# A graph layer in groups of four tiles: the last group divided into two groups of two

### What does this kernel compute?

```python
Wh = h @ W
Whc = Wh.reshape(B, C, 64, Fd)
e = leaky(squeeze(Whc @ a), 0.2)
blocks = adj.reshape(B, C, 64, C, 64)[:, idx, :, idx, :]       # diagonal blocks
scores = softmax(blocks * e[..., :, None], axis=-1)
out = einsum('bcij,bcjf->bcif', scores, Whc)
y = leaky(out @ W1 + b1, 0.01)
y = leaky(y @ W2 + b2, 0.01)
y = y @ W3 + b3
z = y + out
z = (z - mean(z)) / sqrt(var(z) + 1e-5) * ln_g + ln_b
...
x = layernorm(x + z)                                           # no gain, no bias
```

### Which lines change?

The last group of four tiles becomes two groups of two, so there are 33 groups. Every instruction takes the number of tiles of its group. A two-tile group has one half instead of two, and one tile of its last normalisation on GpSimd and one on ScalarE. Where two neighbouring groups differ in size, the exponential and the three Newton steps that serve both are issued once for each. The order of the stages on each engine stays as it was.

```diff
-GROUPS = B * N // ROWS
+SIZES = [TG] * 31 + [2, 2]
+GROUPS = len(SIZES)
+FIRST_TILE = [sum(SIZES[:g]) for g in range(GROUPS + 1)]
...
+def norms(g):
+
+    if real(g) and real(g - 1) and tiles(g) == tiles(g - 1):
+        return [(slice(0, 2), tiles(g))]
+    return [(slice(k, k + 1), tiles(g - k)) for k in range(2) if real(g - k)]
...
             def store(g):
...
-                    sync.dma_start(rows_of(out_flat, g), o[g % RING][:, :, :]).then_inc(stored[g % RING], 16)
+                    sync.dma_start(rows_of(out_flat, g), o[g % RING][:, 0:tiles(g), :]).then_inc(stored[g % RING], 16)
...
             def normalised(g):
...
-                    for s in range(TG - 1):
+                    for s in range(tiles(g) - 1):
...
             def newton_1(g):
                 if real(g) or real(g - 1):
...
-                    V.scalar_tensor_tensor(pair(half_ps[g % 2])[:, k, :], stat(g, 1)[:, k, :], EPS,
-                                           y0[g % 2][:, k, :], op0=ALU.add, op1=ALU.mult).then_inc(half_made, 1)
+                    for k, n in norms(g):
+                        last = V.scalar_tensor_tensor(pair(half_ps[g % 2])[:, k, 0:n], stat(g, 1)[:, k, 0:n], EPS,
+                                                      y0[g % 2][:, k, 0:n], op0=ALU.add, op1=ALU.mult)
+                    last.then_inc(half_made, 1)
...
             def scaled_z(g, half):
-                if real(g):
+                if real(g) and 2 * half < tiles(g):
...
             def root(g):
...
-                    S.activation(y0[g % 2][:, k, :], lnv[g % 2][:, k, :], ACT.Exp, scale=-0.5).then_inc(y0_made, 1)
+                    for k, n in norms(g):
+                        last = S.activation(y0[g % 2][:, k, 0:n], lnv[g % 2][:, k, 0:n], ACT.Exp, scale=-0.5)
+                    last.then_inc(y0_made, 1)
```

More of the change, by code:

```diff
@@ L8 @@
 ROWS = TG * P
-GROUPS = B * N // ROWS
-GPB = N // ROWS
-BG = ROWS // BLK
+SIZES = [TG] * 31 + [2, 2]
+GROUPS = len(SIZES)
+FIRST_TILE = [sum(SIZES[:g]) for g in range(GROUPS + 1)]
+BPB = N // BLK
 EPS = 1e-5
@@ L19, in real, with tiles @@
     return 0 <= g < GROUPS
+def tiles(g):
+    return SIZES[g]
+def norms(g):
+    if real(g) and real(g - 1) and tiles(g) == tiles(g - 1):
+        return [(slice(0, 2), tiles(g))]
+    return [(slice(k, k + 1), tiles(g - k)) for k in range(2) if real(g - k)]
 def wait(eng, sem, g, per=1):
@@ L28, in wait_half, with wait_halves @@
 def wait_half(eng, sem, g, half):
-    eng.wait_ge(sem, 2 * g + half + 1)
+    if g >= 0:
+        eng.wait_ge(sem, FIRST_TILE[g] // 2 + half + 1)
+def wait_halves(eng, sem, g):
+    if g >= 0:
+        eng.wait_ge(sem, FIRST_TILE[g + 1] // 2)
 def wait_dma(eng, sems, g, dmas=1):
@@ L140, in rows_of, with wide, each_tile @@
         def rows_of(flat, g):
-            return bass.AP(tensor=flat.tensor, offset=g * (ROWS * F), ap=[[F, P], [P * F, TG], [1, F]])
+            return bass.AP(tensor=flat.tensor, offset=FIRST_TILE[g] * P * F, ap=[[F, P], [P * F, tiles(g)], [1, F]])
         def half_rows_of(g, t):
-            return bass.AP(tensor=x_flat.tensor, offset=(g * ROWS + t * (ROWS // 2)) * F,
-                           ap=[[F, BLK], [BLK * F, TG], [1, F]])
+            return bass.AP(tensor=x_flat.tensor, offset=(FIRST_TILE[g] * P + t * tiles(g) * BLK) * F,
+                           ap=[[F, BLK], [BLK * F, tiles(g)], [1, F]])
         def blocks_of(g, t):
             step = BLK * (N + 1)
[L149 to L156, removed]
+            first = 2 * FIRST_TILE[g] + t * tiles(g)
+            return bass.AP(tensor=adj.tensor, offset=(first // BPB) * (N * N) + (first % BPB) * step,
+                           ap=[[N, BLK], [step, tiles(g)], [1, BLK]])
+        def wide(v, size):
+            return v[:, 0:size].rearrange("p (s o) -> p s o", o=1).broadcast_to([P, size, BLK])
+        def each_tile(v, size):
+            return v[:, :].rearrange("p (o f) -> p o f", o=1).broadcast_to([P, size, F])
         column = lambda v: v.rearrange("(p o) -> p o", o=1)
@@ L168, in load_xe @@
                     for t in range(2 if g else 1):
-                        sync.dma_start(xe[g % RING][BLK * t:BLK * t + BLK, :, :],
+                        sync.dma_start(xe[g % RING][BLK * t:BLK * t + BLK, 0:tiles(g), :],
                                        half_rows_of(g, t)).then_inc(xe_loaded[g % RING], 16)
@@ L175, in load_adj @@
                     for t in range(2):
-                        sync.dma_start(at[g % RING][BLK * t:BLK * t + BLK, :, :],
+                        sync.dma_start(at[g % RING][BLK * t:BLK * t + BLK, 0:tiles(g), :],
                                        blocks_of(g, t)).then_inc(adj_loaded[g % RING], 16)
@@ L182, in load_x @@
                     wait(sync, u_made, g - RING)
-                    sync.dma_start(xt[g % RING][:, :, :], rows_of(x_flat, g)).then_inc(x_loaded[g % RING], 16)
+                    sync.dma_start(xt[g % RING][:, 0:tiles(g), :], rows_of(x_flat, g)).then_inc(x_loaded[g % RING], 16)
             def store(g):
@@ L197, in _ @@
             for k in range(RING):
-                sync.wait_ge(stored[k], 16 * (GROUPS // RING))
+                sync.wait_ge(stored[k], 16 * len(range(k, GROUPS, RING)))
         @block.gpsimd
@@ L215, in probabilities @@
                     wait(pool, inv_made, g)
-                    pool.tensor_tensor(prob[g % 2][:, :, :], prob[g % 2][:, :, :],
-                                       wide(pinv[g % 2]), ALU.mult).then_inc(prob_made, 1)
+                    n = tiles(g)
+                    pool.tensor_tensor(prob[g % 2][:, 0:n, :], prob[g % 2][:, 0:n, :],
+                                       wide(pinv[g % 2], n), ALU.mult).then_inc(prob_made, 1)
             def scores(g):
@@ L222, in scores @@
                     wait(pool, e_made, g)
-                    pool.tensor_tensor(score[g % 2][:, :, :], at[g % RING][:, :, :],
-                                       wide(e_lk[g % 2]), ALU.mult).then_inc(scaled, 1)
+                    n = tiles(g)
+                    pool.tensor_tensor(score[g % 2][:, 0:n, :], at[g % RING][:, 0:n, :],
+                                       wide(e_lk[g % 2], n), ALU.mult).then_inc(scaled, 1)
             def shifted_scores(g):
@@ L228, in shifted_scores @@
                     wait(pool, max_made, g)
-                    pool.tensor_tensor(score[g % 2][:, :, :], score[g % 2][:, :, :],
-                                       wide(smax[g % 2]), ALU.subtract).then_inc(shifted, 1)
+                    n = tiles(g)
+                    pool.tensor_tensor(score[g % 2][:, 0:n, :], score[g % 2][:, 0:n, :],
+                                       wide(smax[g % 2], n), ALU.subtract).then_inc(shifted, 1)
             def residual(g):
@@ L234, in residual @@
                     wait_dma(pool, x_loaded, g)
-                    pool.tensor_tensor(u[g % 4][:, :, :], xt[g % RING][:, :, :], each_tile(b_bc),
+                    n = tiles(g)
+                    pool.tensor_tensor(u[g % 4][:, 0:n, :], xt[g % RING][:, 0:n, :], each_tile(b_bc, n),
                                        ALU.add).then_inc(u_made, 1)
@@ L286, in e_sums @@
             def e_sums(g, s):
-                if real(g):
+                if real(g) and s < tiles(g):
                     wait_dma(dve, xe_loaded, g, 2)
@@ L291, in e_sums @@
                                                   accum_out=e_x[g % 2][:, s:s + 1])
-                    if s == TG - 1:
+                    if s == tiles(g) - 1:
                         tile.then_inc(e_summed, 1)
@@ L297, in maxima @@
                     wait(dve, scaled, g)
-                    V.tensor_reduce(smax[g % 2][:, :], score[g % 2][:, :, :], op=ALU.max,
+                    n = tiles(g)
+                    V.tensor_reduce(smax[g % 2][:, 0:n], score[g % 2][:, 0:n, :], op=ALU.max,
                                     axis=AX.X).then_inc(max_made, 1)
@@ L303, in exp_sums @@
                     wait(dve, exp_made, g)
-                    V.tensor_reduce(psum_[g % 2][:, :], prob[g % 2][:, :, :], op=ALU.add,
+                    n = tiles(g)
+                    V.tensor_reduce(psum_[g % 2][:, 0:n], prob[g % 2][:, 0:n, :], op=ALU.add,
                                     axis=AX.X).then_inc(sum_made, 1)
@@ L309, in inverses @@
                     wait(dve, sum_made, g)
-                    V.reciprocal(pinv[g % 2][:, :], psum_[g % 2][:, :]).then_inc(inv_made, 1)
+                    V.reciprocal(pinv[g % 2][:, 0:tiles(g)], psum_[g % 2][:, 0:tiles(g)]).then_inc(inv_made, 1)
             def first_variance(g):
@@ L315, in first_variance @@
                     wait(dve, var1_made, g)
-                    V.tensor_copy(stat(g, 1)[:, 0, :], var1[g % 2][:, :]).then_inc(var1_copied, 1)
+                    V.tensor_copy(stat(g, 1)[:, 0, 0:tiles(g)], var1[g % 2][:, 0:tiles(g)]).then_inc(var1_copied, 1)
             def second_variance(g):
                 if real(g):
-                    wait(dve, mv_made, g, 2)
```

(91 more changed lines are left out.)

### What does the profiler show before the change?

The page is one execution under the profiler, slowest core; times in us unless marked ns, Lnnn a source line. Parts: engine busy times, 40 slices in busy tenths (PEclk is TensorE's granted clock), DMA queues, the critical chain, the costliest instruction groups (busy, mean ns, idle before and its releaser), DMA issues. The chain is left out here.

```text
span 188.4 us, 4529 instructions
## 1 busy us (share of the span) xinstructions
PE 168.9 (90%) x1009; PEld 127.0 (67%) x1009; DVE 163.2 (87%) x1007; ACT 161.4 (86%) x619; POOL 139.7 (74%) x236
## 2 busy tenths in 40 slices
PE   2859899999999999999999999999999999999400
PEld 1345677778777777777877777877777777777200
DVE  1485479999999999999999999999999999877780
ACT  2355799999999999999999999999999999988621
POOL 4233566688888888888988888888888888984633
PEclk9978999999999999999999999999999999999955
DMA  4889996778777657667665666676735111131113
GB/s 109 217 199 213 207 221 174 187 221 217 210 214 196 193 158 208 188 165 192 169 171 168 189 189 186 197 195 186 207 117 167 56 56 36 37 100 61 56 56 111
DMA packets 70075, 30.12 MB, mean 160 GB/s; under 512 B 20000, under 2 KB 70048, under 8 KB 70048
## 3 DMA queue, kind: packets, MB, share of 16 engines
q1 hardware_dynamic: 68480, 29.31, 59.3%
q10 hardware_dynamic: 1568, 0.53, 1.2%
HBM read 21.43 MB, written 8.39 MB: 158 GB/s over the span
## 5 line engine op out<-in xcount | busy, mean ns | idle before, releaser
L243 POOL TENSOR_SCALAR o<-r,rstd,nmr 128x128 f32<-128x128 f32 x96 | 41.9, 452 | 7.8 <-DVE nmr L353 7.7
L614 PEld LDWEIGHTS sx_ps<-pT,x 128*128 128x128 f32 x256 | 34.2, 195 | 15.9 <-issue 15.8
L235 POOL TENSOR_TENSOR u<-x,b_bc 128x512 f32<-128x512 f32 x32 | 40.8, 1276 | 0.0
L229 POOL TENSOR_TENSOR score<-score,smax 128x256 f32<-128x256 f32 x32 | 19.6, 612 | 25.8 <-DVE smax L298 25.8
L639 PE MATMUL z_ps<-W3c,y 128*128 128x128 f32 x256 | 37.0, 288 | 1.7 <-ACT y L515 1.7
L361 DVE SCALAR_TENSOR_TENSOR z_ps<-z_ps,rstd,g_bc 128x128 f32<-128x128 f32 x128 | 36.2, 351 | 0.2
L523 ACT ACTIVATE sq_junk<-z_ps 128x128 f32<-128x128 f32 x128 | 33.6, 276 | 1.9 <-PE z_ps L639 1.6
L614 PE MATMUL sx_ps<-pT,x 128*128 128x128 f32 x256 | 34.7, 280 | 0.5 <-ACT pT L496 0.5
L639 PEld LDWEIGHTS z_ps<-W3c,y 128*128 128x128 f32 x256 | 31.0, 191 | 6.1 <-ACT y L515 1.8
L633 PEld LDWEIGHTS z_ps<-Wc,sx 128*128 128x128 f32 x256 | 33.6, 192 | 1.5 <-issue 0.3
L289 DVE CUSTOM_DVE_ANT_0 e_junk<-xe,own_ps 128x128 f32<-128x128 f32 x128 | 32.9, 280 | 1.1 <-DMA xe<-in_x 1.1
(11 more groups left out here) (65 smaller groups left out, 238.7 us busy)
## 6 DMA issues: line engine op xcount, KB each, us to landing
x<-in_x SPq DMA_DIRECT2D x32, 256.0 KB, 3.2
out<-o SPq DMA_DIRECT2D x32, 256.0 KB, 3.2
xe<-in_x SPq DMA_DIRECT2D x63, 128.0 KB, 3.4
adj<-in_adj SPq DMA_DIRECT2D x64, 64.0 KB, 2.9
W_sb<-in_L_gnn_W ACTq DMA_DIRECT2D x3, 64.0 KB, 3.2
xe<-in_x ACTq DMA_DIRECT2D x1, 128.0 KB, 3.0
W_sb<-in_L_gnn_W SPq DMA_DIRECT2D x1, 64.0 KB, 1.9
b_bc<-in_L_gnn_b ACTq DMA_DIRECT2D x1, 64.0 KB, 4.2
```

Source lines behind the costliest of these rows:

```text
L235: pool.tensor_tensor(u[g % 4][:, :, :], xt[g % RING][:, :, :], each_tile(b_bc), ALU.add).then_inc(u_made, 1)
L243: last = pool.tensor_scalar(o[g % RING][:, s, :], r[g % RING][:, s, :], rstd[(g + 1) % RING][:, 1, s:s + 1], nmr[g % RING][:, s:s + 1], op ...
L614: last = T.matmul(sx_ps[:, s * P:(s + 1) * P], xt[g % RING][:, s, :], pT[g % 2][:, s, :, :].rearrange("p t i -> p (t i)"), start=True, sto ...
```

### How fast was the old version?

| what | value |
|---|---|
| time, median of 3 runs | 190.91 us (190.34 to 191.31) |
| the profiled execution's own time | 190.18 us |
| its span in the profile | 188.4 us |
| TensorE busy | 168.9 us (90%) |
| VectorE busy | 163.2 us (87%) |
| ScalarE busy | 161.4 us (86%) |
| GpSimd busy | 139.7 us (74%) |
| mean granted clock of TensorE | 0.966 |

### What happened to the run time?

Slower: a run takes 0.69% more time than it did.

| what | before | after |
|---|---|---|
| time, median of 7 runs | 190.4 us (190.32 to 191.31) | 191.73 us (191.33 to 192.65) |
| ratio | | 1.0069, 95% interval 1.0051 to 1.0086 |
| the profiled execution's own time, its span | 190.18, 188.4 us | 191.73, 189.9 us |
| TensorE, VectorE busy | 168.9, 163.2 us | 170.3, 164.8 us |
| ScalarE, GpSimd busy | 161.4, 139.7 us | 163.7, 140.3 us |

A forecast was written before the change was run, and what follows sets the result against it. The drain was taken to wait on a serial round trip, not a full engine. Two rounds cost 2.9 us more, less 0.9 normalisation and 0.5 store: 1.5 us slower, 192.4 us, likely 191.1 to 193.4.

The forecast's parts named there:

- The main cause: In the drain, one serial round of 4.36 us becomes two with half the tiles, 7.3 us together: 2.9 us later.
- doubled instructions: In the first half group's round, the exponential and three Newton steps are issued twice, put at 0.5 us.
- a half round: In the drain, a two-tile group's round costs about 1.4 us latency plus 1.9 us elementwise work, 3.3 us.
- The probability copy on ScalarE, one turn later: Half of a probability copy, one round later and ahead of the logarithms on ScalarE, adds about 0.2 us.
- What comes back at the end: After the last round, GpSimd's last normalisation gives back 0.86 us and the last store perhaps 0.5.
- The smaller last store: At the kernel's end, a last store of 128 KB for 256 gives back perhaps 0.5 us, an estimate.
- The strongest way to the other side: Ahead of the drain, halved products and activations let rounds start about 2 us sooner, giving about 190.4 us.

### Why was the prediction right: one more serial round in the drain?

The forecast was 192.4 us, slower by 1.5, in a range from 191.1 to 193.4; measured were 191.73 us against 190.4, slower by 1.33.

**The main cause.** The prediction named it: the last group of four tiles is followed by no other work, so its norms run as a bare chain, of variances on VectorE, logarithm and exponential on ScalarE, Newton steps, scaling, residual sum, statistics. Cut in two, the group needs that chain twice. The second trip through ScalarE takes 1.40 us from the copy of the variances to the scaling, with VectorE idle for 0.56 us of it and the rest spent on instructions of a few elements. With that one trip taken out between the two half groups (the second was scaled by the root of the first, and its own root was made later), and all elementwise work and the doubled instructions kept, the kernel took 1.0006 of the time before (0.9984 to 1.0029), where the change took 1.0069, and its drain, from the first half group's variances to the end of the span, was 10.13 us against 11.23. So the price of the trip, 1.1 us, is shown by a run. It is the largest of the losses and not the only one: the trips cost 1.73 us more in all (1.40 for the second, 0.33 for doubled instructions in the first), the elementwise parts 0.82, and 1.35 comes back at the end. That the net loss is about one trip is a matter of these sizes. With the rewritten code but 32 whole groups the kernel took 1.002 (0.9999 to 1.0041), and the drain was 10.0 us, as before: what the drain loses is due to the division, not to the rewriting.

**What a half round costs.** The prediction put it at 1.4 us of latency and 1.9 us of elementwise work, 3.3 us, against 4.36 for the whole group's round. It gave no row from which the 1.9 comes out, but it held. The elementwise parts took 1.85 and 1.92 us, and the second round 3.3 us from copy to variances. Half of the whole group's 2.95 would be 1.48; two half groups thus lose 0.82 us together. The instructions have the same shapes as before (scaling and statistics 128x128, sum 128x256), so what is lost is overlap: in the whole group the first residual sum started at 180.79 us, before the scaling of all four tiles ended at 180.88, and in the half group at 181.06, after its scaling had ended at 181.03. This is read from the traces; no run took it away by itself.

Stages ahead of the drain do have smaller instructions. The Trainium skill, in "VectorE: DVE Perf Modes", the section on the TRN2 errata, says that operations reading SBUF pay a fixed extra time per instruction. By that, halving an instruction does not halve it, and the trace agrees: the row maximum took 0.41 us over 128x256 elements and 0.27 over 128x128.

**The doubled instructions** (two exponentials and two of each Newton step where sizes differ) were put at 0.5 us, without a row. They measured 0.33 against the whole group's trip (1.74 against 1.41), and issuing them once saved 0.28 (a round of 3.31 us against 3.59). This term was too large by 0.2.

**The probability copy on ScalarE, one turn later,** was to add 0.2 us. It added nothing in the sum. The copy of half a group ran at 173.92 us for 0.56 us, ahead of the logarithms of the turn before the drain. That turn grew from 4.52 to 4.67 us, but others gave it back: the five turns from the copy at 154.25 to that at 178.34 took 24.09 us, and after the change, from 154.62 to 178.67, 24.05. The step that failed is that the prediction took one late stage by itself and not the sum of the turns around it.

**What comes back at the end.** At the very end GpSimd normalises one tile and not three, which was 0.86 us by forecast and 0.85 measured. The smaller last store was put at 0.5, and is: the stores of 256 and 128 KB landed after 2.3 and 1.8 us, and the span ends 2.3 us after the last normalised tile where it was 2.8. The Trainium skill, in "DMA: Bandwidth & Descriptors", the section on the anatomy of one DMA, gives for DMAs issued by GpSimd, and not by SyncE as here, a fit of 2.0 us and the bytes at 436 GB/s. Worked out from that page, an estimate would be 2.6 and 2.3 us, so 0.3 back; here both are shorter and the gap is 0.5, and the measurement stands.

**The sum.** 2.9 - 0.9 - 0.5 = 1.5 us was forecast. The drain gave 1.73 + 0.82 - 0.02 - 0.85 - 0.5 = 1.2, and 1.17 when measured at once. The two rounds were put at 7.3 us and took 6.91: the doubled instructions and the probability copy were put too high. That the measured 1.33 us lies closer to 1.5 than the drain's 1.17 does is luck: in the profiled executions 0.33 us more was there ahead of the drain, for which the forecast had no term, as it said that the change acts only at the drain. Half a microsecond of the 0.7 between 192.4 and 191.73 comes from the base, 190.91 us of three runs that seven put at 190.4.

**The strongest way to the other side** was that shorter products and activations would let the drain start 2 us sooner. Those five turns became 0.04 us shorter. With the two half groups in the middle, a turn cut to half groups took 4.08 us at the least where whole ones take 5.02, and the kernel took 1.0236 of the time before: in a pipeline of some five groups, nearly the whole price of a turn was paid for the additional group there. TensorE, which never rests in whole turns (40.23 of 40.23 us), was busy 41.93 of the 44.53 us of nine turns around the half groups.

### What carries over to other kernels?

At the drain of a pipeline, ask first whether the last stage is throughput or a bare chain of small dependent instructions. If it is a chain, price one round as a fixed trip and a part that grows with size: dividing the last group pays the fixed trip again (1.4 us here) and loses overlap (0.8), and gets back only what hangs on size at the very end (0.85 of normalisation, 0.5 of store). In a software pipeline whose turn mixes the stages of several groups, an additional small group can cost nearly a whole turn where its neighbours are whole, as it did here in the middle (4.4 of 5.02 us).

### What did the runs show of the hardware that was not expected?

- The start is not the same from one profile to the next. VectorE's first copy of a variance came at 22.94 us before the change and 23.18 after; in kernels whose first 15 groups are the same it came at 23.41 (32 whole groups), 22.50 (no round trip), 22.68 (one instruction where sizes meet) and 22.70 (half groups in the middle). That is a spread of 0.9 us, as large as most effects here, and it carries on nearly unchanged: 0.24 us at the first copy are 0.33 at 178 us. With one profile of each kernel, it is open whether it belongs to the execution or to the kernel. A drain is therefore better compared from its own first instruction than from the span's start.
- In the last 2 of 40 slices, where TensorE is 0 tenths busy, the granted clock falls to 0.5 before the change, the lower of its two levels (1.2 of 2.4 GHz); after it, to 0.7 and 0.5. It cost nothing: the last half group's products end at 180.70 us, 1.56 us before its variances are copied at 182.26.
